# Moving the first-norm statistics and the rows of h within VectorE's order of a fused graph and feed-forward kernel

## The edit

In a steady step the statistics of the next tile's first norm (`ln1_stats`), which stood at the head of VectorE's order ahead of `norms`, now stand behind the residual sums, one half behind each half of `x1_rows`. The next tile's rows of `h` (`ln1_rows`), of which two stood behind `norms` and two behind `kT_lo_part`, now stand behind the two halves of `q_rows`. GpSimd's `rstd1_rows` moves from the head of its step to the end. The first step no longer computes the statistics of tile 2. No operation is added or dropped.

```diff
--- before.py
+++ after.py
@@ -899,12 +899,12 @@
                 prev = not (isinstance(i, int) and i == 0)
                 t = i - 1
 
-                if not (isinstance(i, int) and i == 1):
+                if prev:
+                    norms(t)
+                else:
                     ln1_stats(i + 1, 0)
                     ln1_stats(i + 1, 1)
-                if prev:
-                    norms(t)
-                ln1_rows(i + 1, (0, 1))
+                    ln1_rows(i + 1, (0, 1))
                 y_lo_chunk(i, "yl", 0)
                 if prev:
                     language_edges(t)
@@ -920,18 +920,21 @@
                 y_lo_chunk(i, "yg", 1)
                 if prev:
                     kT_lo_part(t)
-                    ln1_rows(i + 1, (2, 3))
                     y_lo_chunk(i, "yg", 2)
                     y_lo_chunk(i, "yg", 3)
                     x1_rows(t, 0)
+                    ln1_stats(i + 1, 0)
                     x1_rows(t, 1)
+                    ln1_stats(i + 1, 1)
                     scales(t, 0)
                     v_lo_rows(i, 0)
                     scales(t, 1)
                     v_lo_rows(i, 1)
                     q_rows(t, 0)
+                    ln1_rows(i + 1, (0, 1))
                     v_lo_rows(i, 2)
                     q_rows(t, 1)
+                    ln1_rows(i + 1, (2, 3))
                     v_lo_rows(i, 3)
                     qT_rows(t, 0)
                 else:
@@ -947,8 +950,6 @@
                     rhs_chunk(2)
                     v_lo_rows(i, 3)
                     rhs_chunk(3)
-                    ln1_stats(2, 0)
-                    ln1_stats(2, 1)
                 for k in range(C - 1):
                     hT_lo_chunk(i + 1, k)
                 if prev:
@@ -1042,14 +1043,15 @@
 
             def body(i):
                 prev = not (isinstance(i, int) and i == 0)
-                rstd1_rows(i + 1)
                 if prev:
                     inverse_norms(i - 1)
                     if not (isinstance(i, int) and i == 1):
                         y_rows(i - 2)
                     rstd2_rows(i - 1, 0)
                     rstd2_rows(i - 1, 1)
+                    rstd1_rows(i + 1)
                 else:
+                    rstd1_rows(i + 1)
                     pool.wait_ge(rhs_steps, 1)
                     nc.gpsimd.partition_all_reduce(rhs_amax_all, rhs_amax, P, RMAX).then_inc(rhs_all, 1)
```

## What the kernel has to compute

```python
# x (64, 128, 512): 64 graphs of 128 nodes; adj (128, 128); weights (512, 512)
h = layernorm(x)                                  # first norm
z_l, z_g, v = h @ W_lang.T, h @ W_grav.T, h @ W_V.T
zn  = z_l / max(norm(z_l), 1e-8)
A_l = max(zn @ zn.T, 0) * not_eye
A_g = exp(-max(sq + sq.T - 2 * z_g @ z_g.T, 0) / (2 * sigma**2)) * not_eye
K   = w * row_stochastic(A_l * adj) + (1 - w) * row_stochastic(A_g * adj)
x   = x + (K @ v) @ W_O.T
lhs = layernorm(x)                                # second norm
# int8-style product: rows of lhs and columns of rhs scaled by absmax/127, rounded
x   = x + (q(lhs) @ q(rhs)) * lhs_scale * rhs_scale
```

## Baseline

| | |
|---|---|
| median of 3 runs | 814.73 us (814.16 to 816.69) |
| span of the profiled execution | 813.4 us |
| all three timed runs | 814.73, 814.16, 816.69 us |
| TensorE (PE) busy | 731.3 us, 90% |
| VectorE (DVE) busy | 692.5 us, 85% |
| ScalarE (ACT) busy | 340.1 us, 42% |
| GpSimd (POOL) busy | 217.5 us, 27% |
| chain that ended last | PE 54%, DVE 36%, issue 7% |

### One profiled run, no edit

How to read it: one execution, slowest core, us unless ns; L and a number is a source line. 1 busy time by engine, 2 the same in 40 slices (tenths; PEclk the granted TensorE clock), 3 DMA queues, 4 the chain that set the end, 5 groups by cost and what they waited for, 6 DMA issues and landing times.

```text
span 813.4 us, 12386 instructions
## 1 busy us (share of the span) xinstructions
PE 731.3 (90%) x3928; PEld 596.2 (73%) x3928; DVE 692.5 (85%) x1857; ACT 340.1 (42%) x593; POOL 217.5 (27%) x194
## 2 busy tenths in 40 slices
PE   7999997979979797997979899797988979799973
PEld 6878886868768686886868678686867868687751
DVE  4899979798897979979797997979799797978897
ACT  4423442534434353443535444253444425344351
POOL 0011024060421506033050603305060230605115
PEclk9999999999999999999999999999999999999997
DMA  7210101111020110202011020111102011100102
GB/s 261 104 53 1 53 1 52 52 52 52 0 103 0 52 52 25 78 0 78 25 52 52 0 103 0 55 48 52 52 0 103 0 52 52 52 0 1 53 0 104
DMA packets 20081, 39.08 MB, mean 48 GB/s; under 512 B 992, under 2 KB 1120, under 8 KB 20064
## 3 DMA queue, kind: packets, MB, share of 16 engines
q1 hardware_dynamic: 20064, 38.87, 13.6%
HBM read 22.09 MB, written 16.78 MB: 48 GB/s over the span
## 4 chain that ended last, share of the span: by engine, by line
PE 54%; DVE 36%; issue 7%; ACT 1%; DVEq 1%; DMA 1%; SPq 0%; POOL 0%
PE ring L306 35%; PE gram L402 11%; DVE ae L824 7%; DVE st L691 4%; DVE hT_lo L679 3%; DVE y_lo L679 3%; DVE ae L840 2%; DVE ae L801 2%; DVE deg L831 2%; PE ring L437 2%; PE ring L333 2%; DVE coef L838 2%; DVE ae L818 1%; PE ring L354 1%; DVE kmat L842 1%
## 5 line engine op out<-in xcount | busy, mean ns | idle before, releaser
L529 ACT ACTIVATE y_hi<-ring 128x512 fp32r<-128x512 f32 x130 | 77.8, 600 | 162.3 <-PE ring L306 159.4
L306 PE MATMUL ring<-wvo_hi,hT_lo 128*128 128x512 f32 x256 | 101.9, 398 | 0.0
L306 PE MATMUL ring<-wvo_hi,hT_hi 128*128 128x512 f32 x256 | 100.9, 394 | 0.9 <-DVE y_lo L679 0.9
L306 PE MATMUL ring<-wvo_lo,hT_hi 128*128 128x512 f32 x256 | 101.1, 395 | 0.0
L1022 POOL TENSOR_TENSOR rstd<-ve,minus_half 128x4 f32<-128x4 f32 x16 | 16.2, 1012 | 313.3 <-DVE ve L697 313.3
L679 DVE TENSOR_TENSOR y_lo<-ring,y_hi 128x512 fp32r<-128x512 f32 x130 | 84.5, 682 | 7.9 <-ACT y_hi L529 7.7
L1041 POOL TENSOR_TENSOR rstd<-ve,minus_half 128x2 f32<-128x2 f32 x32 | 22.4, 701 | 222.2 <-DVE ve L697 222.2
L1032 POOL TENSOR_TENSOR y<-y,x 128x512 f32<-128x512 f32 x60 | 80.0, 1333 | 4.7
L1030 POOL TENSOR_TENSOR y<-y,rhs_scale 128x512 f32<-128x512 f32 x60 | 79.4, 1323 | 0.0
L402 PE MATMUL gram<-y_lo,hT_hi 128*128 128x256 f32 x256 | 72.3, 283 | 0.0
L402 PE MATMUL gram<-y_hi,hT_hi 128*128 128x256 f32 x256 | 72.3, 283 | 0.0
(11 more groups left out here) (150 smaller groups left out, 1779.4 us busy)
## 6 DMA issues: line engine op xcount, KB each, us to landing
xr<-in_x_dram SPq DMA_DIRECT2D x16, 1024.0 KB, 5.3
out_dram<-y SPq DMA_DIRECT2D x15, 1024.0 KB, 4.3
xr<-in_L_gnn_W_lang_dram SPq DMA_DIRECT2D x4, 256.0 KB, 5.6
y<-in_L_gnn_W_O_dram SPq DMA_DIRECT2D x1, 1024.0 KB, 8.1
xr<-in_L_gnn_W_grav_dram SPq DMA_DIRECT2D x1, 1024.0 KB, 10.3
x<-in_L_gnn_W_V_dram SPq DMA_DIRECT2D x1, 1024.0 KB, 13.7
y<-in_L_ffn_rhs_dram SPq DMA_DIRECT2D x1, 1024.0 KB, 8.3
out_dram<-xr SPq DMA_DIRECT2D x4, 256.0 KB, 2.1
```

The source lines that it names most:

```text
L306: mm = nc.tensor.matmul(dst, lhs(a, k), rhs(b, k), start=(n == 0), stop=(n == last))
L529: return nc.scalar.activation(dst, src, ACT.Copy)
```

## Expected

TensorE's 4.3 us wait for `kmat`, set by VectorE's chain with GpSimd's part inside, was the gap: 1.5 us sooner, about 0.3 given back, net 1.2 us for 13 tiles, about 15.5 us, so 799.5 us, range 793 to 808.

## On the chip

New time over old: 0.977, so faster.

The changed kernel took 796.58 us (median, 795.63 to 797.66) against 814.66 us for the kernel before in the same comparison: a ratio of 0.977, 95% interval 0.9755 to 0.9786, or 18.1 us less. The profiled execution of the changed kernel has a span of 794.3 us.

What follows compares the result with a forecast made beforehand.

Steps and rivals of the forecast that it cites:

- 1.5 us sooner: Head of the tile: without the first-norm statistics VectorE reads the diagonals, GpSimd starts its passes and `kmat` comes 1.5 us sooner.
- The two rows of `h` at the head: VectorE chain ahead of `kmat`: the two rows of `h` leave it too, with no gain of their own counted.
- The 0.3 us given back at the rear: Behind the residual sums: 5.5 us of moved work puts the last row of `h` near 444.0, against 443.7 wanted by TensorE.
- the term of 1.2 us: Net gain per tile, 1.5 us at the head less about 0.3 at the rear, for 13 tiles with statistics at the head.
- The rear as the new bound: VectorE's rear work bounds: last row of `h` 2 us later, about 0.5 us lost per tile, near 821 us; chance of slower 0.08.

## Afterwards

### Why the prediction was right

The forecast was 799.5 us, 15.2 less than before; 796.58 us were measured, inside the range, and by the mechanism that it gave: VectorE reads the gram diagonals late, GpSimd's passes over `y` start late by that, and the end of those passes sets `kmat`, for which TensorE waits.

**The main cause.** The next tile's statistics, four operations on 128x512 with what belongs to them, 3.5 us in front of the gram diagonals, made VectorE read the diagonals 2.1 us behind the start of their transposes instead of 0.64. That held back GpSimd's inverse norms and the eight passes over `y` behind them, and `kmat` starts 1.32 us behind the last pass. With the statistics out of the way the passes ended 1.55 us sooner, `kmat` came 1.55 us sooner, and TensorE's one long wait fell from 4.3 to 2.7 us. With only the rows of `h` moved and the statistics left in front, the time stayed at 815.4 us. With 3.2 us of like work put back in front of the diagonals, the changed kernel went back from 796.6 to 813.3 us; with the same work behind the diagonals, to 809.5. With the statistics behind the diagonals but still ahead of `kmat`, the passes ended as early as in the changed kernel, VectorE came last instead, and the time was 807.65 us: the gain needs both, the early start of GpSimd and a VectorE that is free by the time the passes end.

**"1.5 us sooner."** The prediction had `kmat` come 1.5 us sooner because short VectorE operations on SBUF end where a GpSimd pass ends. Both held: 1.55 us, and operations on 8 columns took 1.06 to 1.20 us each beside the passes and 0.17 us in the kernel in which the passes were over by then. The Trainium skill, in "SBUF — State Buffer", "SBUF: two separate sides", says that the two engines share a port pair as an exclusive lock, taken by VectorE operations in a two-port mode, or with two SBUF inputs while the GpSimd operation reads SBUF. By that rule, an operation of 0.17 us would end only when the pass under way ends; the trace agrees (with the rows of `h` alone moved, an operation on 8 columns begun at 416.58 ended at 417.64, the pass beside it at 417.62).

**The two rows of `h` at the head.** The prediction let them "leave this chain too" and put no gain on it. That was right: with the rows of `h` moved and nothing else, VectorE reached the gravity edges 1.4 us sooner, and `kmat` came 0.16 us sooner.

**The 0.3 us given back at the rear.** The prediction placed the moved work behind the residual sums and let the last row of `h` come 0.3 us after TensorE wants it. The size was right. With TensorE's wait filled by products whose results are thrown away, in both kernels, its clock stays at the upper level and the two can be compared: the way from `kmat` to the next gram transposes was 29.75 us in the kernel before and 30.01 in the changed one, 0.26 us. That it was so close is in part luck. The 443.7 at which TensorE "would want" the row matches the end of VectorE's own wait, at 445.23, shifted by 1.5; the transposes of those rows began at 445.03 in the kernel before, which gives 443.5, and 0.5 us given back.

**What the sum left out.** It counted 13 steps at 1.2 us, 15.5 in all, and had no term for TensorE's clock. With the wait filled and the clock held in both kernels the new order is worth 1.33 us in a step, 17.3 in 13. Without the filling, the granted clock was at its lower level behind the wait for `kmat` in every step before, and stayed at the upper one in 5 of 14 after. Such a step is 45.7 us long, the others 46.8 to 47.1. In the others the slow products cost the changed kernel more than they cost the kernel before: filling the wait shortened such a step by 1.0 to 1.3 us in the changed kernel and by 0.7 to 1.0 in the other. The two effects almost cancel; the net was about 1.5 us to the good. So of the 3 us between the 15.2 forecast and the 18.1 measured, about 2 are the term of 1.2 us, a tenth too small, and the rest is near the size of the missing one.

**The ends.** In step 14 of the two profiled executions `kmat` was 20.0 us sooner (686.93 against 706.93). About 0.5 of that was there already in step 1, and says nothing: the kernel before and its copy with the wait filled, which do the same work up to there, differ by 0.4 at that point. The last full step, whose head never held statistics, gave 0.8 back. The two spans are 19.1 us apart, 1.0 more than the medians, so this account by steps is good to about 1 us.

**The rear as the new bound.** The prediction's strongest way to a loss was that VectorE's work at the rear takes over and brings the last row of `h` 2 us later than placed. The rear did become VectorE's (its wait of 3.8 us there is gone), but the row came with TensorE's need for it: TensorE stood idle for at most 0.33 us ahead of the transposes of those rows.

### What to carry to other kernels

Before moving work off a chain, find which engine's operations its last links wait for: here 2 us taken off VectorE alone brought nothing, and 1.5 us of earlier start for another engine's long run of passes brought nearly all, as long as VectorE had no other work left ahead of `kmat` (with the statistics left there, more than half of the gain was gone). Put long work that has no hurry behind the small operation that another engine waits for. And where a wait of TensorE of some microseconds is left, look at the granted clock just behind it, in windows and not in the mean of the page: filling it, with results thrown away, was worth 7.8 us here on top of the change.

### What the runs showed of the hardware

- The profile page's row of the clock shows 9 in 39 of 40 slices in both kernels, while the granted clock was 0.61 to 0.68 over 4.4 us of each of the 14 steps with the wait before. The mean over the run, 0.974 in the changed kernel and 0.993 with its wait filled, shows that something is there.
- After waits of the same length (2.7 us in two steps in a row, with the same work in front) the clock fell in one step and not in the next. Over the six kernels without fillers it fell behind all 26 waits of 4.1 to 4.3 us, behind 35 of 39 of 3.3 to 3.7 us, and behind 13 of 19 of 2.7 us. What tells the steps apart was not tried.
- GpSimd passes hold up only some of VectorE's work: statistics on 128x512 inside a pass took 1.29 us for two, as they did without one, while an operation on 128x8 took up to 1.20 us instead of 0.17. A GpSimd operation on 128x4, shown as 1.07 us long, held nothing up: `deg` ran inside it in 0.17 us.
